# One ring of seven PSUM banks for both attention passes and the side stages of an adaLN transformer block

### Which function is being tuned?

```python
mod = (silu(c) @ wmod).reshape(2, 6, 1, 128)          # sa, ca, ga, sb, cb, gb
h = layernorm(x) * (1 + ca) + sa
q, k, v = heads(h @ qkv_w + qkv_b); q, k = rotary(q), rotary(k)
attn = softmax(causal(q @ k.T * HD ** -0.5))          # (2, 16, 1024, 1024)
x = x + ga * ((attn @ v) @ out_w + out_b)
h = layernorm(x) * (1 + cb) + sb
onehot = one_hot(argmax(softmax(h @ w_router.T)))
f = leaky(einsum("bsd,ehd->bseh", h, w_fc), 0.5) ** 2
x = x + gb * einsum("bseh,edh,bse->bsd", f, w_proj, onehot)
```

### Which lines change?

The three rings become one. A list `uses` holds every fill of a bank (pass A, pass B, side) in TensorE's order; fill number n takes bank n modulo 7 and waits for the reader of fill n - 7, whatever kind that was. `ps_o` stays alone, and the plan of slots is the same. Side stages now count their semaphores over four pairs in place of two and two. The last unit's FFN stages, which had used two of pass A's banks, join the ring. `keep_warm` writes into the bank that is to be filled next and waits for its reader first. The changed lines of the readers (VectorE and ScalarE) are cut here.

```diff
@@ -182,12 +182,10 @@
     order = list(PRE) + [st for i in range(slots) for st in stages.get(i, [])]
-    side_job, count = {}, {"side": 0, "tail": 0}
+    side_job = {}
     for st in order:
         for k in range(BANKS_OF.get(st[0], 0)):
-            ring = "tail" if st[0] in HIDDEN + ("y0", "y1") and st[1][0:2] == UNITS[-1] else "side"
-            side_job[(st[0], st[1], k)] = (ring, count[ring])
-            count[ring] += 1
+            side_job[(st[0], st[1], k)] = len(side_job)
     group_no = {}
     for i in sorted(b_at):
         group_no.setdefault(b_at[i][0:2], len(group_no))
@@ -195,6 +193,13 @@
     prep_no = {u: n for n, u in enumerate(PREPS)}
     unit_no = {u: n for n, u in enumerate(UNITS)}
     pe_at = {i - 1: sts for i, sts in stages.items()}
+
+    uses = [("side", (st[0], st[1], k)) for st in PRE for k in range(BANKS_OF.get(st[0], 0))]
+    for i in range(slots):
+        uses += [("a", i)] if i in a_at else []
+        uses += [("b", i)] if i in b_at else []
+        uses += [("side", (st[0], st[1], k)) for st in pe_at.get(i, []) for k in range(BANKS_OF.get(st[0], 0))]
+    use_no = {use: n for n, use in enumerate(uses)}
     qparts = nc.dram_tensor("qparts", (B * 2, 5, HD, H, HALF), BF16)
     kparts = nc.dram_tensor("kparts", (B * 2, PARTS, HD, H, HALF), BF16)
@@ -277,11 +282,9 @@
         fg = sb("fg", [P, 4, HALF])
         y = sb("y", [P, TU, D])
-        NA = 3
-        ps_a = bank("ps_a", NA)
-        ps_b = bank("ps_b", 2)
+        NB = 7
+        ps = bank("ps", NB)
         ps_o = bank("ps_o")
-        ps_s = bank("ps_s", 2)
         s_ldx = [sem(f"s_ldx{i}") for i in range(B * 2)]
         s_ldct, s_ldmod, s_ldqkv, s_ldbv = sem("s_ldct"), sem("s_ldmod"), sem("s_ldqkv"), sem("s_ldbv")
@@ -311,10 +314,12 @@
         def side(st, k=0):
-            ring, j = side_job[(st[0], st[1], k)]
-            if ring == "side":
-                return ps_s[:, j % 2, :], j % 2, j // 2
-            return ps_a[:, 1 + j % 2, :], 2 + j % 2, j // 2
+            j = side_job[(st[0], st[1], k)]
+            return bank_of("side", (st[0], st[1], k)), j % 4, j // 4
+
+        def bank_of(kind, which):
+
+            return ps[:, use_no[(kind, which)] % NB, :]
         def side_ready(eng, st, k=0):
             ap, i, use = side(st, k)
@@ -807,13 +812,34 @@
         @block.tensor
         def _(pe):
+            def bank_free(n):
+
+                if n < NB:
+                    return
+                kind, which = uses[n - NB]
+                if kind == "a":
+                    pe.wait_ge(s_max, which + 1)
+                if kind == "b":
+                    pe.wait_ge(s_exp, bank_no[which] + 1)
+                if kind == "side":
+                    j = side_job[which]
+                    pe.wait_ge(s_sfree[j % 4], j // 4 + 1)
+
+            reached = [0]
+
+            def take(kind, which):
+
+                n = use_no[(kind, which)]
+                bank_free(n)
+                reached[0] = n + 1
+                return ps[:, n % NB, :]
+
             def fill(st, k=0):
-                ap, i, use = side(st, k)
+                _, i, use = side(st, k)
+                ap = take("side", (st[0], st[1], k))
                 if use:
                     pe.wait_ge(s_sfree[i], use)
-                elif i >= 2:
-                    pe.wait_ge(s_max, len(a_at))
                 return ap, s_side[i]
             def run(st):
@@ -919,10 +945,11 @@
                                              start=(c < c1), stop=(c == c1))
                     last.then_inc(full_, 1)
-            def keep_warm(n, to=ps_a):
-
+            def keep_warm(n):
+
+                bank_free(reached[0])
                 for _ in range(n):
-                    pe.matmul(to[:, 0, :], identb[:, :], maska[:, :, :].rearrange("p h k -> p (h k)"),
+                    pe.matmul(ps[:, reached[0] % NB, :], identb[:, :], maska[:, :, :].rearrange("p h k -> p (h k)"),
                               start=True, stop=True)
             def stack_ready(s):
@@ -936,9 +963,7 @@
                 b, half, g = STEPS[s]
                 if i == 0 or a_at[i - 1][0] != s:
                     stack_ready(s)
-                if i >= NA:
-                    pe.wait_ge(s_max, i - NA + 1)
-                dst = ps_a[:, i % NA, :]
+                dst = take("a", i)
                 if kind == "diag":
                     pe.matmul(dst, identb[:, :], maska[:, :, :].rearrange("p h k -> p (h k)"), start=True, stop=False,
                               skip_group_check=True)
@@ -959,11 +984,10 @@
                     pe.wait_ge(s_ones, 1)
                 if gi == 0 and h0 == 0:
                     pe.wait_ge(s_mstack[s % 2], 48 * (s // 2 + 1))
-                if n >= 2:
-                    pe.wait_ge(s_exp, n - 1)
+                dst = take("b", i)
                 for j in range(nh):
                     h = HG * g + h0 + j
-                    last = pe.matmul(ps_b[:, n % 2, j * w:(j + 1) * w], kst[:, kh, h, kt * P:kt * P + P],
+                    last = pe.matmul(dst[:, j * w:(j + 1) * w], kst[:, kh, h, kt * P:kt * P + P],
                                      qst[:, half, h, c0:HALF], start=True, stop=True)
                 last.then_inc(s_b, 1)
@@ -991,26 +1015,22 @@
             keep_warm(WARM_PRE["start"])
             for st in PRE:
                 run(st)
-                keep_warm(WARM_PRE.get(st[0], 0) if st[1] in (0, (0, 0)) else 0)
+                if st[0] in WARM_PRE and st[1] in (0, (0, 0)):
+                    keep_warm(WARM_PRE[st[0]])
             for i in range(slots):
                 if i in a_at:
                     pass_a(i)
                 if i in b_at:
                     pass_b(i)
                 if i < min(b_at):
-                    keep_warm(1, ps_b)
+                    keep_warm(1)
                 if i in v_at:
                     times_v(*v_at[i])
                 if i > max(a_at) and i in b_at:
-                    if i == max(a_at) + 1:
-                        pe.wait_ge(s_max, len(a_at))
                     keep_warm(1)
                 for st in pe_at.get(i, []):
                     run(st)
                     if i > max(b_at) and st[0] in WARM_POST:
-                        if st[0] == "n3":
-                            pe.wait_ge(s_max, len(a_at))
-
                         if st[0] == "n3" or st[1] == last_piece(len(UNITS) - 1):
                             keep_warm(WARM_POST[st[0]])
```

More of the change, by code:

```diff
@@ L612, in exp @@
                 w = HALF - c0
-                src = ps_b[:, n % 2, 0:nh * w].rearrange("p (h q) -> p h q", h=nh)
+                src = bank_of("b", i)[:, 0:nh * w].rearrange("p (h q) -> p h q", h=nh)
                 act.activation(pt[:, G % NP, h0:h0 + nh, 0:w], src, ACT.Exp, scale=SCALE).then_inc(s_exp, 1)
@@ L798, in _ @@
                     dve.wait_ge(s_a, i + 1)
-                    src = ps_a[:, i % NA, 0:nh * nk].rearrange("p (h k) -> p h k", h=nh)
+                    src = bank_of("a", i)[:, 0:nh * nk].rearrange("p (h k) -> p h k", h=nh)
                     if s >= 2 and a_at[i - 1][0] != s:
```

### What did one profiled run look like?

The page is one execution under the profiler, slowest core; times in us unless marked ns, Lnnn a source line. Parts: engine busy times, 40 slices in busy tenths (PEclk is TensorE's granted clock), DMA queues, the critical chain, the costliest instruction groups (busy, mean ns, idle before and its releaser), DMA issues.

```text
span 393.3 us, 6879 instructions
## 1 busy us (share of the span) xinstructions
PE 359.5 (91%) x2383; PEld 165.7 (42%) x2383; DVE 258.7 (66%) x566; ACT 218.3 (56%) x415; POOL 100.9 (26%) x185
## 2 busy tenths in 40 slices
PE   6968889998788999999999989999999999999866
PEld 3435335443443433434533433444434444534544
DVE  3358668876986787668787785686877776213254
ACT  5150146664245676585576654754767666694333
POOL 4341383426410243300402111101113034213110
PEclk9998969999788999999999998999999999999999
DMA  7357212222030001420230400400000000000000
GB/s 245 116 179 169 69 42 62 64 62 68 19 85 0 3 1 67 118 46 2 67 84 3 120 2 1 122 2 29 1 2 5 1 3 2 3 1 2 27 2 27
DMA packets 12337, 18.86 MB, mean 48 GB/s; under 512 B 3600, under 2 KB 8592, under 8 KB 12176
## 3 DMA queue, kind: packets, MB, share of 16 engines
q1 hardware_dynamic: 12016, 18.04, 15.9%
q10 hardware_dynamic: 288, 0.39, 0.3%
HBM read 12.98 MB, written 5.24 MB: 46 GB/s over the span
## 4 chain that ended last, share of the span: by engine, by line
PE 73%; DVE 6%; issue 4%; ACT 4%; POOL 2%; ACTq 0%; DVEq 0%; POOLq 0%
PE ps_o L986 18%; PE ps_b L966 15%; PE ps_a L948 14%; PE ps_a L943 4%; DVE tmax L803 3%; PE ps_s L905 3%; PE ps_a L925 3%; PE ps_s L918 3%; PE ps_s L854 2%; ACT pt L614 2%; PE ps_s L872 2%; PE ps_s L886 1%; PE ps_s L911 1%; DVE rot L712 1%; PE ps_a L918 1%
## 5 line engine op out<-in xcount | busy, mean ns | idle before, releaser
L803 DVE TENSOR_REDUCE tmax<-ps_a 128x1 f32<-128x512 f32 (+3 forms) x304 | 187.6, 658 | 71.5 <-PE ps_a L948 70.7
L614 ACT ACTIVATE pt<-ps_b 128x512 f32<-128x512 f32 (+1 forms) x304 | 165.5, 574 | 111.5 <-PE ps_b L966 110.1
L948 PE MATMUL ps_a<-kst,qst 72*128 72x128 bf16 (+3 forms) x576 | 115.2, 281 | 4.2 <-DVE tmax L803 4.1
L966 PE MATMUL ps_b<-qst,kst 75*128 75x512 bf16 (+3 forms) x384 | 114.5, 332 | 2.3 <-DVE tmax L803 0.5
L986 PE MATMUL ps_o<-pt,v_sb 128*32 128x512 f32 (+3 forms) x768 | 84.2, 511 | 3.0 <-ACT pt L614 2.2
L948 PEld LDWEIGHTS ps_a<-kst,qst 72*128 72x128 bf16 x576 | 50.5, 100 | 73.0 <-DVE tmax L803 42.3
L510 POOL TENSOR_SCALAR_AFFINE_SELECT pt<-pt 128x512 f32<-128x512 f32 x64 | 40.2, 635 | 81.8 <-ACT pt L614 81.7
L966 PEld LDWEIGHTS ps_b<-qst,kst 75*128 75x128 bf16 x384 | 34.9, 99 | 32.5 <-ACT pt L614 20.3
L925 PE MATMUL ps_a<-maska,identb 128*128 128x512 bf16 x96 | 31.1, 420 | 3.3 <-POOL maska L447 3.3
L986 PEld LDWEIGHTS ps_o<-pt,v_sb 128*32 128x32 f32 x768 | 15.5, 109 | 31.5 <-issue 17.1
L481 POOL CAST negp<-negm 128x16 bf16<-128x16 f32 x16 | 3.1, 196 | 96.7 <-DVE negm L733 96.7
(11 more groups left out here) (107 smaller groups left out, 301.5 us busy)
## 6 DMA issues: line engine op xcount, KB each, us to landing
qst<-qparts SPq DMA_DIRECT2D x48, 96.0 KB
kst<-kparts SPq DMA_DIRECT2D x48, 96.0 KB
qparts<-part SPq DMA_DIRECT2D x4, 384.0 KB, 2.6
kparts<-part SPq DMA_DIRECT2D x4, 384.0 KB, 2.7
xs<-in_x SPq DMA_DIRECT2D x4, 256.0 KB, 6.9
rope_sb<-in_rope SPq DMA_DIRECT2D x1, 1024.0 KB, 7.0
qparts<-part SPq DMA_DIRECT2D x4, 256.0 KB, 2.9
qst<-negt SPq DMA_DIRECT2D x48, 4.0 KB, 1.7
```

The lines of the kernel that those rows point to most:

```text
L614: act.activation(pt[:, G % NP, h0:h0 + nh, 0:w], src, ACT.Exp, scale=SCALE).then_inc(s_exp, 1)
L803: dve.tensor_reduce(dst, src, AX.X, ALU.max).then_inc(s_max, 1)
L948: last = pe.matmul(dst[:, j * nk:(j + 1) * nk], qst[0:ROWS, half, h, r * P:r * P + P], kst[0:ROWS, kh, h, k0:k0 + nk], start=(kind != "dia ...
L966: last = pe.matmul(ps_b[:, n % 2, j * w:(j + 1) * w], kst[:, kh, h, kt * P:kt * P + P], qst[:, half, h, c0:HALF], start=True, stop=True)
```

### How fast was the old version?

| | before |
|---|---|
| median of 3 runs, us | 393.53 |
| profiled execution: its own time, us | 395.01 |
| profiled execution: span, us | 393.3 |
| mean granted TensorE clock | 0.97 |
| TensorE (PE) busy, us | 359.5 (91%) |
| VectorE (DVE) busy, us | 258.7 (66%) |
| ScalarE (ACT) busy, us | 218.3 (56%) |
| GpSimd (POOL) busy, us | 100.9 (26%) |

### Faster or slower?

New time over old: 0.9927, so faster.

The kernel with one ring of seven banks takes 391.23 us (median of 20 runs, 389.59 to 394.5); the kernel before, in 20 runs beside it, takes 394.04 us. The ratio is 0.9927, 95% interval 0.9902 to 0.9952: 0.7% faster, 2.8 us.

What follows compares the result with a forecast made beforehand. The prediction took TensorE to bound the kernel where the change acts. It summed 393.5 - 2 (pass A's tmax waits) + 0.5 (pass B waiting for VectorE) - 0.5 (clock) = 391.5 us, range 387.5 to 396.0.

Steps and rivals of the forecast that it cites:

- three of its terms: Minus 2 us for pass A's tmax waits, plus 0.5 for pass B waiting for VectorE, minus 0.5 for the clock.
- there is no wait there to remove: Where both passes run without side stages, banks come back 3.5 slots later, slightly looser, but with no wait to gain from.
- 2 us from pass A: In slots without pass B, running seven banks ahead takes away perhaps half of the 4.6 us of tmax waits: minus 2 us.
- the next wait, for VectorE's own backlog: Close behind the tmax waits stands a 1.50 us wait for on, which limits what their removal gives.
- The waits were also misplaced: The tmax waits were said to lie between 80 and 120 us, where VectorE must also rotate q and k.
- The clock was to give 0.5 us: From 100 to 120 us the clock was 0.83; fewer gaps there may add 0.5 us of gain.
- The clock had also been read too high: Between 120 and 360 us the granted clock was said to be 0.92 or more.
- The feared way: In three preparations side banks cut pass A's lead, rotations stall both passes 1 to 2 us each, clock drops: 398.5 us.

Runs made afterwards that it cites:

- all old waits: Kernel after, with pass A waiting for three banks earlier, pass B for two, a side stage for the side bank two earlier: 406.01 us, ratio 1.0277.

### Why was the prediction right in its time, and wrong in its reasons?

The forecast of 391.5 us met 391.23 us, inside the range and with the right sign. That it came so near is luck: three of its terms missed, and their errors cancelled. The gain came in the main from pass B, whose scores ScalarE turns into exponentials, and not from pass A, whose scores VectorE reduces to maxima. With two banks of its own, pass B was often to fill a bank whose exponential was not yet done, and TensorE started late; with the common ring it hardly ever does.

- The step that failed was the sentence that in the stretches with both passes and no side stages the ring is looser, "but there is no wait there to remove". It was read from the list of the matmuls' waits, which had 0.5 us for pass B. The trace before holds 39 starts of pass-B groups after 120 us that come late, by the distance from the start ahead of them, 0.17 us each, 6.7 us in all, and each follows the end of an exponential by 0.05 us; after the change 4 late ones are left, 1.2 us. The list of the matmuls' waits misses them, as the modelled end of the matmul ahead covers most of each; the page before has them at the weight loads of pass B, where exponentials ended 20.3 us of idle time. Making pass B of the new kernel wait again for the exponential of two banks earlier brings 37 of them back, and takes the kernel from 391.5 to 397.5 us (means of 20 and 4 runs). In the corrected span (the span less half of the time at 1.2 GHz) that is 3.1 of the 5.8 us that the change had gained: the main cause of the gain, though not shown to be all of it. Letting it wait for three banks earlier instead leaves the corrected span at 375.4 us, where the new kernel has 375.3.
- The forecast took 2 us from pass A, which should stop less for VectorE's reductions. These waits did fall from 4.6 to 1.7 us, and it was worth nothing that can be measured: with the wait of pass A for the reduction of three banks earlier put back alone, the kernel took 390.24 us. What was right is the remark that the next wait, for VectorE's own backlog, stands close behind; in the new kernel the waits for the negated maxima, the output of attention and the masked exponentials rose from 4.4 to 11.6 us. The waits were also misplaced: only 2.1 of the 4.6 us lie between 80 and 120 us, and the other 2.5 us before 60 us.
- The clock was to give 0.5 us. It took up to 3.3 (with the 0.40 us that a us at 1.2 GHz costs over the runs of before, 2.6): the time at 1.2 GHz rose from 22.5 to 29.0 us on average, and half of the difference is lost where TensorE sets the pace. The corrected span fell by 5.8 us, from 381.1 to 375.3; 5.8 less 3.3 is 2.5 us, near the 2.8 us that the medians show. The clock had also been read too high: from 120 to 140 us it was 0.91 before, and not 0.92 or more.
- The feared way, that pass B now stalls with VectorE when side banks stand in the ring, is seen only in small: after 120 us the late groups of both passes together fell from 6.7 to 2.5 us, of which pass A, which had none before, has 1.3.

Two things stay open. Pass B's old wait by itself takes back 3.1 of the 5.8 us of corrected span, so the other 2.7 us aren't tied to one wait. With all old waits added the corrected span is 382.1 us, 1.0 above the kernel before and 3.7 above pass B's wait alone; pass A's wait alone cost nothing, so the side stages' two banks, or the waits together, may hold the rest, and the side stages' wait was not put back by itself. And why some kernels get more time at 1.2 GHz was measured but not tested: in the traces before and after the stretches lie near 30, 45 to 55, 105, 120 and 235 us, some of them next to waits of TensorE for VectorE or GpSimd, and a kernel with pass A on its own three banks had 36.3 us of it and took 396.96 us, though its corrected span was 375.7.

The Trainium skill, Perfetto Trace Analysis, section "Optimization Strategy", says that a gap which comes again and again on the engine that should be saturated can mean too few buffers in SBUF or PSUM for the next tile. The trace agrees, with 39 gaps on an engine 91% busy. In section "Matmuls" it tells one to rotate independent groups of matmuls through different banks. Here the depth of each rotation mattered too: with pass A at two banks in place of three, and pass B at three, the corrected span was 386.3 us, against 380.6 us for the kernel before beside it.

### What carries over to other kernels?

Where TensorE is the limit, read the idle time of its weight loads as well as of its matmuls, and measure its starts against each other, before calling a ring of banks deep enough: from 300 to 320 us TensorE was recorded as busy for 19.86 of 20 us before, and four pass-B groups started late there. Idle time of weight loads alone is no loss: pass A's stood idle 42.3 us for the reductions before, and again 42.3 us with pass A on its own three banks, where the corrected span had nearly all of the gain. Look then at which engine empties the ring that the late starts follow, and consider pooling rings that take turns in a fixed order before moving banks from one to another, since the giver may have been just deep enough. And judge such a change by the time at each clock as well, as a better order can lose half of its gain, or all of it, to stretches at the low clock.

### What did the runs show of the hardware?

- A bf16 matmul of 512 columns is recorded with 0.38 us and lets the next start after 0.22 us; one of 384 columns with 0.33 and 0.17 us. TensorE's busy time is no measure of the work: with all 2383 matmuls recorded it is 353.9 us in the trace with pass A's old wait, 359.5 us before and 369.7 us with all old waits. The 348.0 us of the kernel after lack 33 matmul records.
- The time at 1.2 GHz differs from run to run of one kernel (17.1 to 30.8 us in 21 runs of the kernel before) and more between orders of the same work: 22.5 us on average before, 41.1 us with all old waits on the common ring. Half of the difference between these two is 9.3 us, while their mean device times are 10.4 us apart.
- 301 additional semaphore waits on TensorE that are mostly met cost nothing that can be measured (390.24 against 391.23 us; the interval is 1.6 us to either side).
- A wait of 0.58 us stood at the weight load of a late matmul, while the matmul's own row showed no idle time.
